# Differential attention of an eight-core kernel: two maps in lockstep instead of two halves of one map

**Trace summary.** The page is one execution under the profiler, slowest core; times in us unless marked ns, Lnnn a source line. Parts: engine busy times, 40 slices in busy tenths (PEclk is TensorE's granted clock), DMA queues, the critical chain, the costliest instruction groups (busy, mean ns, idle before and its releaser), DMA issues.

```text
span 656.2 us, 10971 instructions; the slowest of 8 cores (634.3 to 656.2 us)
## 1 busy us (share of the span) xinstructions
PE 607.8 (93%) x4150; PEld 434.9 (66%) x4150; DVE 409.2 (62%) x990; ACT 299.3 (46%) x621; POOL 238.0 (36%) x293
## 2 busy tenths in 40 slices
PE   4999899998999999999999997889998997999994
PEld 3687688897954444444444446668787885778894
DVE  3567772339685665576575516867958574697564
ACT  2322153222116445445445541375884447669431
POOL 2763466335321000300544603805824280461211
PEclk9888788887799999999999999979999896999988
DMA  5301013000222000100111101000302110000000
GB/s 147 118 7 45 27 33 136 1 1 4 68 92 66 32 21 28 52 1 20 52 57 48 50 2 42 0 1 2 121 5 65 32 48 14 11 14 6 10 17 24
DMA packets 18721, 24.92 MB, mean 38 GB/s; under 512 B 5466, under 2 KB 12780, under 8 KB 18668
## 3 DMA queue, kind: packets, MB, share of 16 engines
q1 hardware_dynamic: 18668, 24.22, 12.1%
HBM read 17.67 MB, written 0.66 MB: 28 GB/s over the span
## 4 chain that ended last, share of the span: by engine, by line
PE 69%; DVE 10%; ACT 6%; DMA 5%; POOL 5%; issue 2%; SPq 2%; POOLq 0%; DVEq 0%; ACTq 0%
PE ps L1177 13%; PE pw L194 10%; PE ps L194 9%; PE ps L1130 7%; PE pw L1162 7%; PE ps L879 4%; PE pw L879 3%; ACT d_sm L1505 2%; PE pw L1078 1%; PE ps L1078 1%; DMA d_hs<-x 1%; DMA staging<-in_L_attn_Wo 1%; POOL d_ss L2115 1%; PE ps L1260 1%; DMA staging<-in_L_attn_Wq 1%
## 5 line engine op out<-in xcount | busy, mean ns | idle before, releaser
L1745 DVE TENSOR_REDUCE c_mx<-ps 128x1 f32<-128x512 f32 x153 | 100.6, 688 | 57.7 <-PE ps L1130 46.1
L1443 ACT ACTIVATE c_p<-pw 128x644 f32<-128x644 f32 x128 | 89.6, 706 | 93.2 <-PE pw L1162 66.3
L1177 PE MATMUL ps<-c_p,c_v 128*64 128x322 f32 x512 | 96.9, 459 | 0.3 <-ACT c_p L1443 0.3
L1162 PE MATMUL pw<-c_qst,c_kst 49*128 49x322 f32 x256 | 67.2, 348 | 0.0
L1130 PE MATMUL ps<-c_kst,c_qst 48*128 48x512 f32 x153 | 66.4, 469 | 0.6 <-DVE c_mx L1745 0.4
L1162 PEld LDWEIGHTS pw<-c_qst,c_kst 49*128 49x128 f32 x256 | 39.0, 185 | 29.8 <-issue 18.8
L1130 PEld LDWEIGHTS ps<-c_kst,c_qst 48*128 48x128 f32 x153 | 27.0, 184 | 38.3 <-DVE c_mx L1745 20.4
L2072 POOL TENSOR_TENSOR c_oo<-c_oo,c_odd 128x96 f32<-128x96 f32 x8 | 3.1, 386 | 126.1 <-DVE c_odd L1797 126.1
L1177 PEld LDWEIGHTS ps<-c_p,c_v 128*64 128x64 f32 x512 | 25.6, 135 | 31.0 <-issue 26.4
L2115 POOL TENSOR_TENSOR d_ss<-d_ss,half 128x16 f32<-128x16 f32 (+1 forms) x11 | 31.7, 2878 | 31.2 <-DVE d_ss L1861 31.2
L1505 ACT ACTIVATE d_sm<-d_sm,d_mx 128x256 f32<-128x256 f32 x80 | 39.6, 505 | 0.0
(11 more groups left out here) (347 smaller groups left out, 1399.9 us busy)
## 6 DMA issues: line engine op xcount, KB each, us to landing
c_kst<-k_parts SPq DMA_DIRECT2D x16, 192.0 KB
staging<-in_L_ffn_wqkv SPq DMA_DIRECT2D x12, 256.0 KB
staging<-in_L_ffn_w SPq DMA_DIRECT2D x10, 248.0 KB
c_qst<-q_parts SPq DMA_DIRECT2D x16, 120.8 KB
xpos<-in_c_xpos SPq DMA_DIRECT2D x2, 768.0 KB, 7.4
staging<-in_L_ffn_w SPq DMA_DIRECT2D x10, 124.0 KB
x<-in_L_attn_x SPq DMA_DIRECT2D x2, 512.0 KB, 6.3
staging<-in_L_ffn_wo SPq DMA_DIRECT2D x4, 256.0 KB
```

The source lines that it names most:

```text
L1162: ins = e.matmul(banks[b0 + h][:, 0:NH], c_kst[n][p0:p0 + 49, sh // 2, 128 * kt:128 * kt + 128], c_qst[n][p0:p0 + 49, sh // 2, NH * h:NH * ...
L1177: ins = e.matmul(pv[64 * h:64 * h + 64, 0:NH], c_v[:, kt, 33 * hd:33 * hd + 64], p[:, NH * h:NH * h + NH], start=kt == 0, stop=kt == 7, sk ...
L1443: e.activation(c_p[q % 4].rearrange("p (h n) -> p h n", h=2), pw[(b0 - 4) // 2][:, :].rearrange("p (h n) -> p h n", h=2)[:, :, 0:NH], ACT. ...
L1745: e.tensor_reduce(c_mx[:, m % 2, qt, h:h + 1], bank_of(c_max_key(m), m, qt, h), AX.X, ALU.max).then_inc(VE, 1)
```

**Starting point.**

| what | value |
|---|---|
| times of three runs | 661.92, 659.18, 701.16 us (median 661.92) |
| profiled execution: its own time, span | 657.97 us, 656.2 us (core 6, the slowest; the others 634.3 to 652.0) |
| busy: PE, DVE, ACT, POOL | 607.8 (93%), 409.2 (62%), 299.3 (46%), 238.0 (36%) us |
| `c_s`, 256 products 49x322 | 67.2 us busy, mean 348 ns |
| `c_w`, 512 records 128x322 | 96.9 us busy, mean 459 ns |
| `c_max`, 153 records 48x512 | 66.4 us busy, mean 469 ns |
| its reduction on DVE, 153 | 100.6 us busy, mean 688 ns |
| exponential on ACT, 128 of 128x644 | 89.6 us busy, mean 706 ns |
| 300 to 320 us: PE, DVE, ACT, POOL, clock | 19.98, 11.69, 9.53, 8.42 us, 1.00 |
| 160 to 180 us: PE, DVE, ACT, POOL, clock | 18.48, 13.94, 5.56, 10.16 us, 0.71 |
| chain: maxima of map 0, its row turned | from 182.87 us, at 188.87 us |
| chain: first scores, last value products | 194.05 us, 382.51 + 1.24 us |
| chain: table loads (ACT L1548 or L1505, 1.28 us each) | at 490.30, 540.43, 543.82, 609.31 us |
| granted clock by core, 0 to 7 | 0.970, 0.970, 0.978, 0.947, 0.970, 0.978, 0.927, 0.931 |

**Reference program.**

```python
def sdpa(q, k, v):
    d = q.shape[-1]
    scores = jnp.einsum('bshd,bthd->bhst', q, k) * d ** (-0.25)
    w = jax.nn.softmax(scores, axis=-1)
    return jnp.einsum('bhst,bthd->bshd', w, v)
...
H, D = (NUM_HEADS, HEAD_DIM)            # 8 heads, 16
q = rope_rotate((x @ Wq.T).reshape(b, s, 2 * H, D)).reshape(b, s, H, 2, D)
k = rope_rotate((x @ Wk.T).reshape(b, s, 2 * H, D)).reshape(b, s, H, 2, D)
v = (x @ Wv.T).reshape(b, s, H, 2, D)
q1, q2 = (q[..., 0, :], q[..., 1, :])   # k1, k2, v1, v2 likewise
attn1 = sdpa(q1, k1, v1)
attn2 = sdpa(q2, k2, v2)
lam = jnp.exp(jnp.sum(lambda_q1 * lambda_k1)) - jnp.exp(jnp.sum(lambda_q2 * lambda_k2)) + LAMBDA_INIT
```

**Change tried.** A step of the loop is no longer one key tile of one map (both query halves), but two key tiles of two maps, 2p and 2p+1, for one half of the queries; the two maps lie in the two halves of the rows. The maps come in plain order, so both rows of maxima of a pair have to be there before its first scores. Maxima of the next pair alternate between its two maps and are paced by the value products. The first 512 columns of the stacks of maps 0 and 1 get loads of their own (`c_early`). The copy of the values (`c_val`) moves from VectorE to ScalarE. Idle products read 512 columns of a weight in place of 128 of the identity. Three functions are touched ahead of use: a one-element Silu and a one-element Exp, and the exponentials of the last layer come after the last Gelu of the one before. The output weights of the first attention get a staging area of their own, and the first loads another order.

```diff
-TURN = (0, 2, 1, 3)
-MAPS = [(n, sh) for n in range(4) for sh in TURN]
+LEAD = 4
+MAPS = [(n, sh) for n in range(4) for sh in range(4)]
...
-            k = max((...), key=lambda k: tail[id(ready[k])])
+            k = max((...), key=lambda k: (ready[k]["first"], tail[id(ready[k])]))
...
-    load("ident", sem="ident")
+    load("ident", sem="ident", lasts=2.2, first=7)
     op("dve", "ident", n=1, took=0.1)
-    weight(("kv",), 0, took=1.0)
-    for bk in (1, 0):
-        load("x_in", bk, sem=f"x{bk}", lasts=4.0)
-    weight(("q",), 1)
-    load("a_const", sem="consts", count=6)
-    load("scl", sem="scl", count=4)
-    load("d_tabs", 0, sem="d_tabs")
-    weight(("ao",), 0)
+    load("x_in", 1, sem="x1", lasts=4.2, first=6)
+    weight(("kv",), 0, took=1.0, lasts=5.2, first=5)
+    load("x_in", 0, sem="x0", lasts=6.2, first=4)
+    weight(("q",), 1, lasts=6.5, first=3)
+    load("a_const", sem="consts", count=6, lasts=4.0, first=2)
+    weight(("ao",), 2, lasts=4.0, first=1)
+    load("scl", sem="scl", count=4, after=[("dma", "w_in", ("wu", 1))])
+    load("d_tabs", 0, sem="d_tabs", after=[("dma", "w_in", ("wu", 1))])
...
+    op("act", "b_silu", after=[("act", "a_out", 5)] + [("dve", "ident")], took=1.5)
+    op("act", "c_exp", after=[("act", "c_hi", nb, qk, m) for nb, qk in ROTATED for m in range(2)] + [("dve", "ident")], took=1.5)
...
-    busy("rotated", 16, [("pe", "c_val", 1, 3)] + rotated)
-    for qt in range(OWN - 1):
-        for h in range(2):
-            busy(("max", qt, h), 2, [("pe", "c_max", 1, qt, h)])
-    busy("stacked", 8, [("pe", "c_max", 0, qt, h) for qt in range(OWN - 2) for h in range(2)])
-    busy("mapped", 24, [("pe", "c_ft", 15)])
+    (busy "turned": 6)
+    busy("parted", 8, rotated)
+    for i in range(3):
+        busy(("rotated", i), 3, [("pe", "c_max", i // 2, 3, 0)] + rotated)
+    for m in SPLIT:
+        for qt in range(OWN):
+            for h in range(2):
+                if not early_max(m, qt, h) and (m, qt, h) != (1, OWN - 1, 1):
+                    busy(("max", m, qt, h), 1, [("pe", "c_max", m, qt, h)])
+    busy("rows", 4, [("pe", "c_row", m) for m in SPLIT] + [("pe", "c_val", 1, i) for i in range(4)])
+    busy("mapped", 20, [("pe", "c_ft", 15)])
+
+    def paced(m, i):
+        pair = m // 2
+        step = 8 * (pair - 1) - LEAD + i * 8 // (22 if pair % 2 == 0 else 20)
+        return [] if not pair else [("pe", "c_w", *divmod(step, 4))] if step >= 0 else [("pe", "busy", "rows")]
...
+    for m in range(2, 16, 2):
+        order = [(k, qt, h) for qt in range(OWN) for h in range(2) for k in (m, m + 1)]
+        for i, key in enumerate(order):
+            behind_it = [("dve", "c_max", *order[i - 2])] if i > 1 else []
+            in_turn[key] = paced(m, 2 * (m % 4 == 0) + i) + behind_it
...
-                op("act", "d_exp", g, hq, r, n=2, after=[("dve", "d_max", g, hq, r)])
+                op("act", "d_exp", g, hq, r, n=2, after=[("dve", "d_max", g, hq, r)] + [("act", "f_ge", 0, 1, 5)] * (l == 1))
...
+def pair_of(t):
+    return t // 2 * 2, t // 2 * 2 + 1
+SPLIT = (0, 1)
+def early_max(m, qt, h):
+    return m in SPLIT and qt < 4 and h == 0
...
             for _ in range(P.idle[name]):
-                    ins = e.matmul(bank_of("busy", name)[:, 0:128], ident[:, :], ident[:, :], start=True, stop=True, skip_group_check=True)
+                    ins = e.matmul(bank_of("busy", name), w3[any_w][:, 0, 0, 0:128], w3[any_w][:, 0], start=True, stop=True, skip_group_check=True)
...
-            def c_s(m, kt):
-                for h in range(2):
-                    ins = e.matmul(banks[b0 + h][:, 0:NH], c_kst[n][p0:p0 + 49, sh // 2, 128 * kt:128 * kt + 128],
-                                   c_qst[n][p0:p0 + 49, sh // 2, NH * h:NH * h + NH], start=True, stop=True, skip_group_check=True)
-                ins.then_inc(PE, 1)
+            def c_s(t, i):
+                two = sorted(enumerate(pair_of(t)), key=lambda v: p0_of(MAPS[v[1]][1]) == rows_of_last[0])
+                rows_of_last[0] = p0_of(MAPS[two[1][1]][1])
+                for kt in (2 * i, 2 * i + 1):
+                    for s in freed("c_s", t, kt):
+                        w.wait_ge(*s)
+                    for k, m in two:
+                        (n, sh), h, b0 = MAPS[m], t % 2, slot["c_s", t, kt]
+                        p0 = p0_of(sh)
+                        ins = e.matmul(banks[b0 + k][:, 0:NH], c_kst[n][p0:p0 + 49, sh // 2, 128 * kt:128 * kt + 128],
+                                       c_qst[n][p0:p0 + 49, sh // 2, NH * h:NH * h + NH], start=True, stop=True, skip_group_check=True)
+                    ins.then_inc(PE, 1)
...
-            def c_w(m, kt):
-                for h in range(2):
-                    ins = e.matmul(pv[64 * h:64 * h + 64, 0:NH], c_v[:, kt, 33 * hd:33 * hd + 64],
-                                   p[:, NH * h:NH * h + NH], start=kt == 0, stop=kt == 7, skip_group_check=True)
-                ins.then_inc(PE, 1)
+            def c_w(t, i):
+                for kt in (2 * i, 2 * i + 1):
+                    p = c_p[(8 * t + kt) % 4]
+                    w.wait_ge(*act("c_val", kt // 4, kt % 4))
+                    w.wait_ge(*act("c_s", t, kt))
+                    for k in range(2):
+                        ins = e.matmul(pv[64 * k:64 * k + 64, 0:NH], c_v[:, kt, 33 * hd:33 * hd + 64],
+                                       p[:, NH * k:NH * k + NH], start=kt == 0, stop=kt == 7, skip_group_check=True)
+                ins.then_inc(PE, 1)
```

More of the change, by code:

```diff
@@ L70, in __init__, with op, load @@
         self.total, self.value = Counter(), {}
-        self.slot, self.room, self.steps = {}, {}, []
-    def op(self, eng, kind, *i, n=1, after=(), takes=(), frees=(), of=None, took=None, land=None, lasts=2.6):
+        self.slot, self.room, self.steps, self.idle = {}, {}, [], {}
+    def op(self, eng, kind, *i, n=1, after=(), takes=(), frees=(), of=None, took=None, land=None, lasts=2.6, first=0):
         took = took or TOOK.get(f"{eng} {kind} {i[0] if i else None}") or TOOK[f"{eng} {kind}"]
         o = dict(eng=eng, kind=kind, i=i, n=n, after=[(e, k, tuple(v)) for e, k, *v in after], takes=list(takes), frees=list(frees),
-                 of=of, took=took, land=land, lasts=lasts)
+                 of=of, took=took, land=land, lasts=lasts, first=first)
         self.ops.append(o)
         self.by_ref[eng, kind, i] = o
-    def load(self, kind, *i, sem, count=1, after=(), lasts=2.6, took=None):
-        self.op("dma", kind, *i, after=after, took=took or 0.6 * count, land=(sem, count), lasts=lasts)
+    def load(self, kind, *i, sem, count=1, after=(), lasts=2.6, took=None, first=0):
+        self.op("dma", kind, *i, after=after, took=took or 0.6 * count, land=(sem, count), lasts=lasts, first=first)
     def arrange(self, banks_for):
@@ L139, in arrange @@
             assert first < 1e8, [(o["eng"], o["kind"], o["i"]) for o in ready]
-            k = max((k for k in range(len(ready)) if times[k] <= first + 0.15), key=lambda k: tail[id(ready[k])])
+            k = max((k for k in range(len(ready)) if times[k] <= first + 0.15), key=lambda k: (ready[k]["first"], tail[id(ready[k])]))
             o, t = ready.pop(k), times[k]
@@ L201, in plan, with weight @@
     op, load = P.op, P.load
[L202 to L207, removed]
+    raw_user, beside = {}, {}
+    def weight(key, raw, scale=False, by=("act", "dve"), after=(), took=0.6, lasts=2.6, first=0):
+        before = [raw_user[r] for r in (raw, *beside.get(raw, ())) if r in raw_user]
+        load("w_in", key, sem="weight_%s" % (raw,), count=2 if key[0] == "w2" and key[2] == 5 else 1, after=before, lasts=lasts, first=first)
         here = ("dma", "w_in", key)
@@ L313, in plan @@
         for i in range(4):
-            op("pe", "c_val", nb, i, after=[("dve", "c_x", nb, k) for k in range(2)] + [("pool", "w_lo", ("v",))], takes=[("c_val", nb, i)])
-            op("dve", "c_val", nb, i, after=[("pe", "c_val", nb, i)] + a_over, frees=[("c_val", nb, i)])
+            op("pe", "c_val", nb, i, after=[("dve", "c_x", nb, k) for k in range(2)] + [("pool", "w_lo", ("v",))] + [("pe", "c_row", 1)] * nb, takes=[("c_val", nb, i)])
+            op("act", "c_val", nb, i, after=[("pe", "c_val", nb, i)] + a_over, frees=[("c_val", nb, i)])
     parted = []
@@ L336, in plan @@
     op("act", "c_lam", after=[("dve", "c_lam", 0)])
+    op("act", "b_silu", after=[("act", "a_out", 5)] + [("dve", "ident")], took=1.5)
+    P.by_ref["act", "b_g", (0, 0)]["after"].append(("act", "b_silu", ()))
+    op("act", "c_exp", after=[("act", "c_hi", nb, qk, m) for nb, qk in ROTATED for m in range(2)] + [("dve", "ident")], took=1.5)
     op("dve", "c_lam", 1, after=[("act", "c_lam")], took=0.1)
     def busy(name, count, after):
-        op("pe", "busy", name, count, after=after + [("dma", "ident")], takes=[("busy", name)], frees=[("busy", name)], took=0.22 * count)
@@ L342, in plan @@
-    busy("rotated", 16, [("pe", "c_val", 1, 3)] + rotated)
-    for qt in range(OWN - 1):
```

(72 more changed lines are left out.)

148 lines of the change are left out of this document (74 added, 74 removed).

**Forecast.** The prediction took TensorE to bound the loop, 19.98 of 20 us busy. It summed 14 us from the loop, minus 2 at its start, plus 5 at the front and 3 from tables: 20 us off about 660, so 640 us, range 622 to 656.

**Outcome.** The kernel now needs 4.7% less time.

The changed kernel takes 629.63 us (median of four runs, 627.40 to 630.84). Its ratio to the kernel before is 0.953, with a 95% interval of 0.947 to 0.959: 31 us less than some 660. Each ratio here is to runs of the kernel before from the same session, and it leaves out the executions that ran longer at a lower clock: one of four without the idle products between the maxima, one of five without the planner's line, and eight of ten with the planner's line alone, whose profiled execution is one of the eight.

The account below looks back on a forecast made before the run.

Parts of the forecast that it names:

- The overlap of the two scores of a key tile: In the loop, two scores in different row halves always overlap: 0.26 us instead of 0.49, 29 us less over 128.
- maxima that lose their partners: In the loop, maxima cost some 0.26 to 0.30 us each instead of about 0.16, giving back 15 us.
- The length of the loop: First scores at 194.05 us to last value products at 383.75 us: 189.7 us for 128 key tiles, 1.48 us each.
- The start of the loop: Both maps of the first pair need maxima: ten more reductions of 0.69 us against eight running early, 2 us lost.
- The front: At the kernel's start, the output weights' load, 9.19 us on the chain, leaves its place behind another load: about 5 us gained.
- The tables: Table loads of 1.28 us each leave the chain: about 3 us gained.
- The strongest way to the other side: In the loop, 140 lone maxima at 0.42 us cancel the scores' saving: about 658 us; chance of within 2%: 0.21.

**Why the kernel became faster, and what of the prediction held.**

The kernel went from some 660 to 629.63 us, 4.7% less (interval 4.1 to 5.3%). The main cause is the loop of the differential attention, from the first scores to the last value products: 196.5 us before on cores at full clock, 178.3 after on cores that had only 0.95 of it. Between single cores with 0.97 of the clock in the loop it is 203.3 against 176.5. Two things shorten it, and they overlap: products in different halves of the array's rows run beside each other, and the new order brings more of them together. A smaller part is that the slowest core now lies closer to the others.

- **The order of the products, by one line of the planner: not foreseen.** The line lets a step of TensorE that depends on another step of TensorE be planned 0.22 us earlier, without a pause between them. With that line alone the loop took 183.8 us at full clock, 12.7 less than before. Taken out of the whole change, it cost 3.5 us of loop, 5 at equal clock, and 6 us of time (635.23 us). The prediction went by the pairs of maps and never named this line.
- **The overlap of the two scores of a key tile: right mechanism, and its parts not confirmed.** The prediction took 29 us off the scores, gave 15 back for maxima that lose their partners, and so had 14 us net for the pairs. With both maps in the same rows, and all else the same, the loop was 7.3 us longer (9 at equal clock) and the kernel 8 to 12 us (637.79 us): that is what the different rows give net. All that comes with the pairs, their steps and pacing too, is worth 12 us of loop at equal clock with the planner's line (188.5 to 176.5) and some 21 without it (203.3 to 181.8). The busy time of the scores fell by 23.2 us, but 11.9 of these are there in the same rows as well; the busy time of the maxima did not rise (66.4 to 62.9 us). So neither the 29 nor the 15 us can be read from the runs.
- **The length of the loop: read too short.** The prediction had it end at 383.75 us, at the end of a long piece of the chain. The last value products start at 390.4 us, so the loop was 196.5 us and not 189.7. The forecast doesn't hang on it, as it adds up savings per key tile.
- **The start of the loop: 2 us of loss foreseen, 6 measured.** The first scores come at 186.3 instead of 180.2 us, medians of the cores. In the changed kernel, the first pair's maxima are mostly made at a granted clock of 0.50, where a product of 512 columns takes 0.72 us instead of 0.42, with idle products of 0.72 us between them; without these the first scores came 2.1 us earlier (184.2 us). But the pairs are not needed for the loss: with the other parts of the change and no pairs the first scores came at 186.5 us in the median, and at 179.5 and 180.2 us on the two cores that kept the full clock from 160 us on. The prediction priced ten more reductions of VectorE and not TensorE's own products at half clock.
- **The front: 5 us of gain foreseen, none found.** The load of the output weights, 9.19 us on the slowest core and 4.6 to 9.6 by core, did leave the chain. But the first product with the down weights of the second layer started at 86.0 to 89.7 us before, on the cores at full clock, and at 87.8 to 91.9 us in the changed kernel (88.6 to 91.0 with the new loads and no pairs). In the load's place came 12.7 us of TensorE's own products, behind an input that lands at 12.2 us. A load on the chain is worth only its distance to what ends next.
- **The tables: 3 us foreseen, 2 found, and not by the edit meant for it.** The part behind the loop took 260.5 us instead of 262.4. The trace has six table loads instead of eight, of 1.28 us each. But the kernel before with the planner's line alone has six as well, and its part behind the loop took 260.7 us. With the new loads, tables, value copies and the line but no pairs it took 258.2 us; what gives these further 2.5 us is open.
- **The spread of the cores: not counted, and worth 8 us.** The slowest core was 12.0 us above the median of the cores before (656.2 to 644.2) and is 3.7 above it after (629.0 to 625.3). In the profiled execution before, cores 6 and 7 (656.2 and 651.5 us) were late ahead of the loop, at a granted clock of 0.81 for most of the time up to 180 us; only core 3 (652.0 us) stood at 0.50 well into the loop, from 160 to 208 us. In the kernel with the other parts of the change but no pairs, such a stretch sets the time: single cores took 621 us, as good as the best of the changed kernel (623.1), and yet it took 648.85 us, because others ran at a granted clock of 0.50, one of them from 168 to 233 us, well into the loop. Every profiled kernel with pairs had all cores at 0.85 or more in the 20 us from 200 us on, and at 1.00 in the next.
- **Pairs and wide idle products together** are worth 3.4% of the time (ratio 0.987 without both, 0.953 with), 19 to 22 us, of which 8 to 12 are the different rows. The order and pacing that come with the pairs are worth 3 us of loop at equal clock (12 less 9); the rest is the clock and the wide idle products, not told apart. That the slow stretch at 0.50 ends earlier with pairs is shown. By which property is open: it isn't the different rows (in the same rows the clock comes back too), nor wide idle products (with narrow ones it comes back too), nor the paired scores themselves, as the stretch ends before the first of them. A rival that no run took apart is the new place of 24 value products of 128x256 just ahead of the loop: in the five profiled kernels with pairs, on 39 of 40 cores the clock came back while they ran (in the changed kernel's slowest core from 184.7 to 189.0 us, with 0.50 granted up to 184 and 1.00 from 188).

The forecast of 640 us, range 622 to 656, held, and its direction too. It held partly because misses offset each other: the front brought 5 us less, the start cost 4 more and the tables gave 1 less, while the line of the planner and the smaller spread, both absent from the sum, brought more than that. The strongest way to the other side, that lone maxima give back all that the scores save, has a true part: maxima do wait for VectorE, but 9.0 us in all, not 140 times.

The Trainium skill, "TensorE: Matmul & The Clock Gate", in "Part 3: Packing small matmuls — row/col tiling", says that small matmuls in distinct row groups run concurrently, and that a weight load overlaps with running matmuls only if its row group differs. This trace agrees: a product for maxima and scores start at 226.03 and 226.04 us, and four scores with two maxima take 0.8 us where singly they would take 1.8. The speed-up here is 2.2 for products in two halves. What the weight loads alone give, no run here shows.

**What to carry to other kernels.**

When products use only half of the array's rows, count how many have a partner from the other half at their side, before and after a change: a second scheme of pairing is worth only what the first one left. Take a change of a planner or a scheduler out by itself, also when it is one line between larger ones. And where the time is that of the slowest of several cores, compare fastest, median and slowest core by stage: a change can bring nothing to the best core and still shorten the kernel.

**What the runs showed of the hardware that was not expected.**

- In one and the same execution, with the same program, cores differ by the granted clock of one stretch: without pairs, core 2 had 1.00 from 160 to 240 us and core 7 had 0.70, 0.50, 0.50 and 0.68, and their spans were 621.8 and 646.9 us. TensorE was busy for 17.2 us of 20 on both in the first of these slices. The two cores' loops took 183.3 and 202.7 us.
- A TensorE that the profile shows as busy didn't bring the full clock back by itself. The same core 7 stood at 0.50 from 168 to 233 us, with TensorE busy for 20.0 and 19.9 of 20 us in 180 to 220. With the planner's line alone, in an execution of 662.87 us, a core stood at 0.50 to 0.55 from 180 to 260 us, with TensorE busy for 20.0, 19.9, 20.0 and 20.0 of each 20 us.
- Before the change, two cores had a granted clock of 0.81 in nearly all slices from 20 to 160 us, and the others 1.00 in most of these, and their first scores came at 190.7 and 193.9 us, those of the others at 175.5 to 185.1. No profile of a kernel with the new loads shows it over that stretch; but neither does the one with the old loads and the planner's line alone, so nothing here points at the loads.
